# Another order of turns for two interleaved batches of a two-layer transformer kernel

### Which function is being tuned?

```python
# x: (16, 512, 128) float32, 16 heads of 8
xn = layernorm(x)
q, k, v = heads(xn @ Wq.T) / sqrt(8), heads(xn @ Wk.T), heads(xn @ Wv.T)
x = x + softmax(causal(q @ k.T + rel_bias)) @ v @ Wo.T            # attention 0
...                                                               # attention 1: causal, rotary q and k,
                                                                  # k and v from a 64-wide latent
x = x + mixture(rmsnorm(x))      # 4 experts of 512, top 1: all 2048 hidden columns are computed
...                                                               # attention 2: all keys, metric on q
x = x + mixture2(layernorm(x))   # 32 experts of 64, top 8, and a shared one
```

### Which lines change?

TURNS is another string; nothing else differs. The same 668 items are done, each stream in its own order; 498 places in the list hold another letter.

```diff
 TURNS = (
-    "cCcccccCcCcCCCccCcmmmmmCcmmmmmmMMCCCMmmmmmCMMMsCsMMpMmMsMsscmspMssMpMssmpMMpsMMsmmmmpSMpSSmSMMPSSPMm"
-    "sspPmssPmSpmspmsMpSmMSSPmSpSsPmPmmssssMpSpsmSPMpSMmPSSMMSPssMpsPMMsmpsspMSSPMpSmSSSMPPMmsspPmsMspssS"
-    "mpSpPmSSpPcSMcmmPSSmcMSPScPSSPmScPPMMPcMCcCmMdmMCcCdsscsdscssppMssdCpscdspdMsspcMcMppCpddcCcDcCSSDSS"
-    "DSPSCSScPPCDCSSDDccPPPcSScCPcccCDPccCDCCcCcCdCCCcccCcCccmccccmccCcccccddccdCcmdcCcdcmmcmdcccmcdcmcmc"
-    "mccccdmmdccCdccCCccCdcdMccmcdcccdcCccCCCddMmcCCMDCmMDDmCMCCCCCCDCCCCCDCCMCCDCmDMMCmDCCCMCCMsDDMCmCCD"
-    "MCCCCCCmmCDsDsDmsCmCCCCpMCmCDCMpssmDsMpMsDCmsmmCsmpMsmsppsmspMsMpMsSmSMpSMSPSmSPMSSPmSMSPpSSMPPSMSPS"
-    "SMPssMMPsspsMspsPMsMpsspspsMspMsspspSSSpSSPpSSPSPScPSSScSPPSSPSPPPCC"
+    "cCcccCcccCccCCmCmCcmcmcmmmmmcMMMmCmCCMMCMmMMmmCMsmmMssMsmmmMMsMpMmMpsmMmsmsMMpmspMspMsMCsMppSSSSpSPs"
+    "SPsmPmsmpsmPssSSpmpSSSPspSPmsPmsmMpsmsPMsMpSmpmSSpSMmmPSmSPMsMPsMPssMpsSmspmSmpSMSPMSpSmMPsmPMssPsmp"
+    "MssMpMpSSpMMcSScmmPMMPmSScSMMmSPScMSPPSSMcssPPccpsMsdcdssPdcCcppsssdCcspdpsscCdCppMCcpdSCcdccSScCSDS"
+    "SPPSSPCDcSSCcDPccCccDcCDcSPScPPDCPCDCDCCCCccmccCdCCmcCcCccccccccccCdccddccccmdCdmmmdccccCccmmdcccccm"
+    "CcCcmmdcmcmcddCccccCcmdmMMcdccCMdcmMccccMCdcCMMcddMMCMcDCCmCDmmCCCCCCmDDmMmDCCCCCCCCMsDDsMCsDMspMsCC"
+    "CCCCCCmspDsMspsCmMpmsmDsmDpmspsmspsmCCCCCCCMspDCMSpSmSDMSPmSPSMSDCpMSPSMSPSmCCCCCCCCPSPMmSSMPSMSPMss"
+    "PMMsspMsMDsCMpsMspssPpMssppssspspSSSpSSPSSPpSPSSPcSPSPSScPPSSDDPPCCC"
 )
```

### What does the profiler show before the change?

How to read it: one execution, slowest core, us unless ns; L and a number is a source line. 1 busy time by engine, 2 the same in 40 slices (tenths; PEclk the granted TensorE clock), 3 DMA queues, 4 the chain that set the end, 5 groups by cost and what they waited for, 6 DMA issues and landing times.

```text
span 529.2 us, 8465 instructions; the slowest of 8 cores (516.7 to 529.2 us)
## 1 busy us (share of the span) xinstructions
PE 452.2 (85%) x3082; PEld 192.5 (36%) x3082; DVE 325.7 (62%) x585; ACT 260.3 (49%) x383; POOL 141.0 (27%) x230
## 2 busy tenths in 40 slices
PE   3676787688898979999999978999999998898882
PEld 3453453323233344434434434333433322121221
DVE  4455777998657555566346668477574857865222
ACT  2544223446567863354244533522212455798981
POOL 5436660002044441200000444384225331000011
PEclk9857666869689987999999996999999999999996
DMA  7646438820320200000000026578054000000000
GB/s 205 220 115 184 120 122 237 288 63 1 62 63 10 54 1 1 2 2 0 3 0 1 0 100 145 160 236 161 1 158 144 23 0 1 2 3 1 2 20 20
DMA packets 30512, 38.81 MB, mean 73 GB/s; under 512 B 3516, under 2 KB 24896, under 8 KB 29568
## 3 DMA queue, kind: packets, MB, share of 16 engines
q1 hardware_dynamic: 29416, 37.76, 25.9%
q10 hardware_dynamic: 1056, 0.52, 0.4%
HBM read 27.98 MB, written 10.09 MB: 72 GB/s over the span
## 4 chain that ended last, share of the span: by engine, by line
PE 62%; ACT 13%; DVE 11%; issue 7%; POOL 4%; DMA 2%; SPq 0%; POOLq 0%; ACTq 0%; DVEq 0%
PE PS L615 12%; ACT probs L923 6%; PE PS L799 6%; PE PS L735 5%; PE PS L810 5%; PE PS L562 5%; PE PS L800 5%; PE PS L589 5%; DVE nmax L1098 5%; PE PS L747 4%; PE PS L546 4%; PE PS L702 2%; DVE PS L1115 2%; PE PS L541 2%; POOL st L1307 1%
## 5 line engine op out<-in xcount | busy, mean ns | idle before, releaser
L1098 DVE TENSOR_REDUCE nmax<-PS 128x2 f32<-128x1024 f32 (+3 forms) x152 | 172.0, 1163 | 58.4 <-PE PS L576 39.2
L923 ACT ACTIVATE probs<-PS 128x1024 f32<-128x1024 f32 (+1 forms) x160 | 143.3, 939 | 77.5 <-DVE PS L1115 47.4
L562 PE MATMUL PS<-kst,qst 48*128 48x512 bf16 (+3 forms) x384 | 67.1, 366 | 17.0 <-DVE nmax L1098 8.9
L589 PE MATMUL PS<-qst,kst 50*128 50x512 bf16 (+3 forms) x384 | 56.6, 347 | 11.1 <-ACT probs L923 7.2
L615 PE MATMUL PS<-probs,vb 128*9 128x512 f32 (+3 forms) x512 | 58.0, 541 | 2.4 <-ACT probs L923 1.1
L1307 POOL TENSOR_TENSOR st<-st,const 128x4 f32<-128x4 f32 x38 | 24.3, 644 | 110.3 <-ACT zb L936 81.9
L1414 POOL TENSOR_SCALAR_AFFINE_SELECT probs<-probs 128x256 f32<-128x256 f32 x64 | 25.2, 407 | 93.8 <-ACT probs L923 93.3
L562 PEld LDWEIGHTS PS<-kst,qst 48*128 48x128 bf16 x384 | 19.8, 98 | 67.1 <-issue 31.6
L1115 DVE TENSOR_TENSOR PS<-PS,biasT 128x512 f32<-128x512 f32 x64 | 37.1, 625 | 11.4 <-PE PS L589 11.0
L1431 POOL TENSOR_TENSOR t<-t,biasT 128x512 f32<-128x512 f32 x22 | 27.9, 1267 | 48.7 <-DVE t L1276 36.1
L589 PEld LDWEIGHTS PS<-qst,kst 50*128 50x128 bf16 x384 | 15.0, 95 | 62.5 <-ACT probs L923 24.8
(11 more groups left out here) (252 smaller groups left out, 611.1 us busy)
## 6 DMA issues: line engine op xcount, KB each, us to landing
biasT<-scratch_weights SPq DMA_DIRECT2D x64, 128.0 KB, 3.5
qst<-scratch_parts SPq DMA_DIRECT2D x24, 192.0 KB, 3.4
kst<-scratch_parts SPq DMA_DIRECT2D x24, 192.0 KB, 4.5
biasT<-in_rel_t SPq DMA_DIRECT2D x2, 1024.0 KB, 10.2
scratch_parts<-q SPq DMA_DIRECT2D x5, 384.0 KB, 3.2
scratch_parts<-k SPq DMA_DIRECT2D x5, 384.0 KB, 2.6
scratch_parts<-q SPq DMA_DIRECT2D x5, 256.0 KB, 2.6
scratch_parts<-k SPq DMA_DIRECT2D x5, 256.0 KB, 2.4
```

The lines of the kernel that those rows point to most:

```text
L562: mm = nc.tensor.matmul(PS[:, place + i, c - keys:c], stack_of(m.qst, i)[:, s, hl // 2, qt * 128:(qt + 1) * 128], stack_of(m.kst, i)[:, s, ...
L589: mm = nc.tensor.matmul(PS[:, ring + i, c:c + T - q0], stack_of(m.kst, i, ROWS + MAX_PARTS)[:, u % 2, hl // 2, kt * 128:(kt + 1) * 128], s ...
L923: act.activation(probs[:, n % 4, :, 0:w], PS[:, r:r + 2, 0:w], ACT.Exp, scale=1.0 if a == 0 else RSQ8).then_inc(free, 2)
L1098: dve.tensor_reduce(m.nmax[:, s, qt].rearrange("p (n i) -> p i n", i=2) [:, :, heads[0] // 2:heads[-1] // 2 + 1], PS[:, place:place + 2, 0 ...
```

### What were the times without the change?

| what | value |
|---|---|
| median of 3 runs (lowest, highest) | 531.42 us (530.87, 548.41) |
| the profiled execution's own time; its span | 531.55 us; 529.2 us |
| spans of the eight cores | 516.7 to 529.2 us |
| granted TensorE clock, mean of a core | 0.897 to 0.927 |
| busy: TensorE, VectorE, ScalarE, GpSimd | 452.2, 325.7, 260.3, 141.0 us |
| chain that ended last: TensorE, ScalarE, VectorE, issue | 62, 13, 11, 7% |
| loads of stacked k from memory (kst), issue to landing | 4.5 us, median |

### What did the forecast say?

Work unchanged, so only TensorE's idle time and clock could change; VectorE was taken to hold the stage after the opening, exponentials and short waits the last attention. 531.4 - 4 - 3.5 = 524 us, range 514 to 534.

### Did it help?

New time over old: 0.939, so faster.

The new order takes 498.43 us (median, 497.54 to 505.51) against 531.14 us before: a ratio of 0.939, 95% interval 0.935 to 0.943.

A forecast was written before the change was run, and what follows sets the result against it.

The forecast's parts named there:

- In the middle TensorE has no gap to give: At 240 to 280 us: TensorE busy 40.0 of 40 us, so an order can't help there; no gain taken.
- The start: Opening: maxima after batch 1's v0 matmuls fill VectorE's 5.50 us idle; most should last, 4 us gained.
- The clock: TensorE's clock could fall from 1.00 to 0.72; one 40 us window costs up to 15 us at worst.
- The end: From 440 us, last attention: batch 1's mixture matmuls fill about a sixth of TensorE's 20.1 us gaps, 3.5 us gained.
- strongest way to the other side: Middle: items too early stall TensorE for bank or operand, gaps lower the clock; near 543 us; slower by over 2%: 0.10.
- the 543 us given: Whole kernel's time if one 40 us window ran at clock 0.72 and the gains were lost.
- mostly beside the last division: End: batch 1's y1, now behind the last values, was to fit mostly beside the last division; no separate size given.

### Why was the prediction wrong?

**The main cause.** The change adds no work and takes none away; it removes TensorE idle time and low clock in the first layer (attentions 0 and 1, first mixture), and that is 24.2 of the 33 us gained: up to the last expert matmul of the first mixture, medians of eight cores, TensorE idled 50.5 us before and 38.2 after, and some 2,200 instructions kept it busy for 247.7 us before and 236.2 after, although three items more (some 3 us) stand ahead of that matmul in the new order. Two stretches carry it and each works alone: with the first 57 turns alone in the new order the kernel took 518.0 us (ratio 0.980), with turns 120 to 337 of the 668 alone 518.7 us (ratio 0.977), median spans of the cores 12 us shorter in each case. The first 92 turns (median span 512.7 us) and the first 119 (511.4 on cores 4 to 7) gave no more than the first 57 (511.1).

**Where it was wrong: the middle.** The step that failed is "In the middle TensorE has no gap to give", shown by one window (40.0 of 40 us busy at 240 to 280 us), from which it followed that an order can't help there. That window, in the first mixture, stood for all of the middle. From 120 us to the first mixture at 207 us the same trace showed TensorE busy 74.56 of 87.1 us at a mean granted clock of 0.86: 12.5 us idle, and more lost to the clock. In the new order this stretch runs at 1.00 with 58.94 of 64 us busy. These are the slowest cores; the medians of the eight are 12.5 us idle at 0.91 before and 4.2 at 1.00 after, and 8.5 at 0.94 with turns 120 to 337 alone. VectorE's waits for the matmuls of row maxima, up to the last expert matmul, fell from 35.7 us to 15.2 with turns 120 to 337 alone, and to 10.3 with the whole change.

**The start was mis-sized.** The prediction closed VectorE's 5.5 us gap ahead of its first reduction and took 4 us. With the first 35 turns alone, which close that gap, the median span fell by 6.4 us and the last expert matmul came 4.9 earlier: right in size. But VectorE had a second gap, busy 3.97 of 10 us at 60 to 70 us on the slowest core, while three projection steps of batch 1 stood in a row. With the first 35 turns new its longest wait there is 5.0 to 5.6 us on every core. The new order sets maxima between the three (8.64 of 10 busy), with the first 57 turns alone that wait is 1.2 us in the median, and the span fell by 12.0 us. The lead was kept: nothing in the later stage ate it.

**The clock was left out of the gain.** It was named as what could change and priced for the slower side only, at 0.72 in place of 1.00 over one window. About half of the first layer's gain came as shorter matmuls: in the stretch up to 120 us the clock rose from 0.72 to 0.79, and from there to the mixture from 0.91 to 1.00 (medians of eight cores). On the slowest core the rows show it following a gap: before, 0.66 and 0.67 at 130 to 140 and 140 to 150 us, with TensorE busy 3.44 of 5 us at 130 to 135 us and the clock at 0.50 right behind it; after, 1.00 from 120 us to the mixture. It does not follow as closely everywhere: four cores of before held 1.00 at 130 to 150 us, though they idled 12.4 to 13.6 us between 120 us and the mixture. The Trainium skill, "TensorE: Matmul & The Clock Gate", section "HAM oscillation — how this bites in real kernels", tells of waits between groups of matmuls that send the array to a lower clock, and of a loop put in another order so that it stays up. The trace agrees with this in the main (0.91 to 1.00, as above). How much a gap costs by its length and how much by the clock behind it was not separated: no run changed the one without the other.

**The end.** 3.5 us were taken for TensorE's 20.1 us of gaps from 440 us on, as a sixth of them filled. A third was: in the last 89 us TensorE idled 20.3 us before and 13.6 after (medians of eight cores), 20.3 to 20.6 in the runs with the old turns there and 13.5 to 13.6 in those with the new. Not all of it became time: from the last expert matmul to the end TensorE's idle time fell by 4.8 us (26.8 to 22.0). In time, the whole change is 9.0 us faster behind that matmul, but turns 120 to 337 alone bring 5.9 of them (some 3 by the three items that they move ahead of it), so about 3.1 are left for the later turns, near the forecast. That is a difference of two runs, and with the first 57 turns alone the same old turns behind the matmul took 3.3 us less than before, so it can't be read closely. Alone, with turns 338 to 668 new behind the old ones, the later turns made the kernel slower: 539.1 us, ratio 1.016. TensorE stands 9.9 us ahead of the maxima of attention 2, whose operands the old order has projected, stored and loaded from seven turns later on than the new one; with the whole change the wait is 2.3 us. That is one half of the danger the prediction named as its strongest way to the other side, an item put too early for its operand; the other half, a long stretch at a low clock, which made up its price, did not come. That 539.1 lies near the 543 us given is chance, and the 543 is added up wrongly: 531.4 and the 15 us given make 546. The new order largely avoids the wait, as its earlier part is matched to its later one.

**A detail.** The sum of batch 1's second mixture, "mostly beside the last division", is not beside it: its addition (0.69 us on VectorE) stands between the last division and the last projection, and TensorE waits 1.0 us until it ends.

**What stays open.** Alone, the first 57 turns shortened the first layer by 9.5 us and turns 120 to 337 by 7.0; together they shorten it by 24.2, so that some 7.7 us come only from both, and no run shows how. The figure is rough: with turns 338 to 668 alone new the last expert matmul came 4.1 us later than before, behind the same first 337 turns, and why is open. Which of the 181 turns changed between 120 and 337 count was not tried.

### What carries over to other kernels?

When one in-order list drives every engine, price a new order stage by stage: for each stretch take the idle time of the engine that sets it and the granted clock, and let no saturated window speak for its neighbours. The Trainium skill, "Perfetto Trace Analysis", section "Optimization Strategy", says that interleaving regimes whose most-contended engine differs may improve the time. The runs agree: row maxima for VectorE set one by one among projections for TensorE gave 12 us of span in the first 57 turns. Take such an order whole: its parts (start, middle, end) were worth 12, 12 and minus 11 us of span alone and 33 together, and a cut where the two orders had not done the same items left TensorE busy 14.9 of 20 us.

### What was not expected of the hardware?

TensorE can look full at half its clock: in the run with the first 35 turns new it was busy 8.9 of 10 us at 60 to 70 us on every core, at a granted clock of 0.50 (1.2 GHz, the lower of its two levels), and VectorE was busy 7.8 us there. With the whole change TensorE was busy 6.1 us there at a mean clock of 0.66, and VectorE 9.6 (medians of eight cores). A busy share without the clock beside it would have called the run with the lower clock the better.
